# The order of a store and the k rows in the sync engine's queue: a transformer block with local and latent attention

## The diff under test

The sync engine's body issues the twelve transfers of k_st for the next group ahead of the store of the first result of group g-2. Before, they stood behind that store. The second store, the number and size of all transfers, and all waits are the same.

```diff
             def body(g, p):
                 turn_x(g, 0), turn_x(g, 1)
                 if g >= 0:
                     load_rows(g)
-                load_residual(g), turn_y(g, 0), turn_y(g, 1), stack_q(g), store(g, 0), stack_k(g), store(g, 1)
+                load_residual(g), turn_y(g, 0), turn_y(g, 1), stack_q(g), stack_k(g), store(g, 0), store(g, 1)
```

## What the kernel has to compute

```python
x = x + attention(layernorm(x))
x = x + ffn(layernorm(x))

def attention(x):
    q, k, v = split(x @ qkv_w + qkv_b)
    local = softmax(where(allowed, q @ k.T * 32 ** -0.5, NEG)) @ v   # 128 keys before each query
    remote = latent_attention(x) @ rout_w + rout_b                   # 64 pooled chunks of 32 tokens
    gate = sigmoid(local @ gl_w + remote @ gr_w)
    return (gate * local + (1 - gate) * remote) @ out_w + out_b

def ffn(x):
    return x @ int4(kernel) + bias + (x @ a) @ b
```

## Where the time went without the edit

| | before |
|---|---|
| time, median of three runs | 480.75 us (479.06 to 485.45) |
| time of the profiled execution | 481.01 us |
| its span, slowest core | 479.3 us |
| spans of the other cores | 473.7 to 475.9 us |
| TensorE matmuls busy | 391.7 us, 82% |
| VectorE busy | 380.6 us, 79% |
| ScalarE busy | 309.5 us, 65% |
| GpSimd busy | 285.9 us, 60% |
| chain that ended last | PE 47%, ACT 19%, DVE 13%, issue 12%, POOL 5% |
| k_st transfers | 96 of 64 KB, 2.0 us to landing |

### One profiled run, no edit

How to read it: one execution, slowest core, us unless ns; L and a number is a source line. 1 busy time by engine, 2 the same in 40 slices (tenths; PEclk the granted TensorE clock), 3 DMA queues, 4 the chain that set the end, 5 groups by cost and what they waited for, 6 DMA issues and landing times.

```text
span 479.3 us, 11840 instructions; the slowest of 8 cores (473.7 to 479.3 us)
## 1 busy us (share of the span) xinstructions
PE 391.7 (82%) x4337; PEld 279.1 (58%) x4337; DVE 380.6 (79%) x763; ACT 309.5 (65%) x982; POOL 285.9 (60%) x285
## 2 busy tenths in 40 slices
PE   0374988688989998799959995999979998788765
PEld 0363776457747864587538862687549765545432
DVE  4898779979899899687957797788967779959661
ACT  1445389849856984499527972698539964967421
POOL 3985124733866785558626783568555845736852
PEclk9997789679989999899979998899989999979997
DMA  6974302340234222822162213712252222000301
GB/s 175 288 202 134 84 2 66 89 111 2 68 90 113 49 62 73 171 47 67 40 170 68 55 24 97 170 24 67 68 133 45 67 68 90 1 2 1 90 22 67
DMA packets 46026, 39.10 MB, mean 82 GB/s; under 512 B 29952, under 2 KB 30976, under 8 KB 45968
## 3 DMA queue, kind: packets, MB, share of 16 engines
q1 hardware_dynamic: 43872, 38.03, 31.3%
q0 software_dynamic: 544, 0.30, 0.4%
q10 hardware_dynamic: 1552, 0.01, 0.2%
HBM read 15.77 MB, written 4.19 MB: 42 GB/s over the span
## 4 chain that ended last, share of the span: by engine, by line
PE 47%; ACT 19%; DVE 13%; issue 12%; POOL 5%; DMA 2%; SPq 1%; DVEq 0%; ACTq 0%; POOLq 0%
PE wide L563 30%; ACT prob L952 6%; PE ps_pt L594 4%; PE ps_loc L610 3%; PE wide L838 3%; ACT qk_f L980 3%; DMA stage<-L_attn_qkv_w 2%; PE ps_prev L577 2%; ACT prob L943 2%; ACT lat_s L998 2%; DVE prob L1525 2%; DVE qk_s L1618 1%; DVE xin L409 1%; POOL prob L1258 1%; ACT stage L1017 1%
## 5 line engine op out<-in xcount | busy, mean ns | idle before, releaser
L952 ACT ACTIVATE prob<-prob,ebias,scales 128x128 f32<-128x128 f32 x256 | 123.3, 482 | 2.1
L1258 POOL TENSOR_TENSOR prob<-prob,pinv 128x512 f32<-128x512 f32 x64 | 66.8, 1044 | 89.1 <-DVE pinv L1534 88.7
L563 PE MATMUL wide<-xT,wqk 128*128 128x256 f16 x768 | 94.2, 282 | 8.7 <-ACT stage L1017 4.5
L943 ACT ACTIVATE prob<-ps_prev 128x512 f32<-128x512 f32 x60 | 35.4, 591 | 91.3 <-PE ps_prev L580 91.2
L1542 DVE TENSOR_TENSOR prob_t<-ps_pt,sides_t 128x1024 f32<-128x1024 f32 x64 | 77.3, 1208 | 16.1 <-PE ps_pt L594 15.8
L563 PEld LDWEIGHTS wide<-xT,wqk 128*128 128x128 f16 x768 | 76.4, 101 | 20.9 <-issue 5.8
L1525 DVE COPY_PREDICATED prob<-own_mask,ps_own 128x512 f32<-128x512 int32 x64 | 46.3, 724 | 25.3 <-ACT prob L943 23.4
L1191 POOL TENSOR_TENSOR qk_s<-qk_f,qk_s 128x512 f16<-128x512 f32 x32 | 37.4, 1169 | 43.5 <-DVE qk_s L1618 43.5
L563 PE MATMUL wide<-wv,xT 128*128 128x512 f16 x192 | 54.0, 441 | 1.6 <-ACT qk_f L980 1.5
L952 ACT ACTIVATION_READ_ACCUMULATOR prob<-prob,ebias,scales 128x1 f32 x256 | 47.8, 187 | 0.0
L594 PE MATMUL ps_pt<-ident,prob 128*128 128x128 f32 x256 | 41.6, 287 | 5.4 <-POOL prob L1258 4.7
(11 more groups left out here) (248 smaller groups left out, 828.9 us busy)
## 6 DMA issues: line engine op xcount, KB each, us to landing
q_st<-qk_s SPq DMA_DIRECT2D x96, 64.0 KB, 2.0
k_st<-qk_s SPq DMA_DIRECT2D x96, 64.0 KB, 2.0
xin<-L_attn_x SPq DMA_DIRECT2D x8, 512.0 KB, 4.7
stage<-L_attn_x SPq DMA_DIRECT2D x8, 512.0 KB, 4.7
y<-stage SPq DMA_DIRECT2D x16, 256.0 KB, 2.4
stage<-L_attn_qkv_w SPq DMA_DIRECT2D x4, 512.0 KB, 10.3
vals<-L_attn_qkv_w SPq DMA_DIRECT2D x1, 1024.0 KB, 17.1
prob_t<-L_attn_rkv_w SPq DMA_DIRECT2D x1, 512.0 KB, 14.2
```

The source lines that it names most:

```text
L563: mm = pe.matmul(outp, lhs(a, k), rhs(b, k), start=(t == 0), stop=(t == len(terms) - 1))
L943: act.activation(dst, ps_prev[:], ACT.Copy).then_inc(prev_out, 1)
L952: ins = act.activation(prob[:, slot(g, s), h, :], prob[:, slot(g, s), h, :], ACT.Exp, scale=s_exp, bias=ebias[:, s % 2, h:h + 1], accum_ou ...
L1258: pool.tensor_tensor(prob[:, slot(g, s)], prob[:, slot(g, s)], pinv[:, s % 2].unsqueeze(2).to_broadcast([P, HQ, P]), ALU.mult).then_inc(no ...
```

## A guess before measuring

The prediction took TensorE's chain, with its waits for k rows at group boundaries, to set the end. 480.75 less 18.64 us idle gave 462.1, plus about 1.5 given back 463.6; it predicted 463.5 us, range 457 to 471 us.

## On the chip

The edit saved 5.3% of the run time.

| | before | after |
|---|---|---|
| time, median of four runs | 480.82 us (479.06 to 485.45) | 456.22 us (455.29 to 456.79) |
| ratio, 95% interval | | 0.947 (0.940 to 0.954) |
| span of the profiled execution, slowest core | 479.3 us | 455.1 us |
| spans of the other cores | 473.7 to 475.9 us | 451.4 to 454.7 us |
| TensorE matmuls busy | 391.7 us, 82% | 386.1 us, 85% |

On the chip of four of the experiments some cores ran whole groups at a lower granted clock, with any kernel, so the times of the slowest core there (474.9 to 492.5 us) say nothing, and I compare only cores with a mean clock of 0.94 or more; the kernel before had 471.6 to 477.5 us on its eight cores in its one execution there with mean clocks of 0.937 to 0.944.

A forecast was written before the change was run, and what follows sets the result against it.

The forecast's parts named there:

- what made TensorE wait: Group starts: twelve k transfers, issued behind the late first store, could start at 281.95 instead of 288.92 us, removing 18.64 us idle.
- the idle time was on the path that sets the end: Five group boundaries: TensorE's work follows the gaps at once, so all 18.64 us come off, 480.75 to 462.1 us.
- The rival forecast: Groups: VectorE and the ScalarE-GpSimd chain set the pace, four fifths of gaps return, 477 us; within 2% had chance 0.07.
- I count nothing for the clock: Stretch with the longest gap: clock fall to 0.73 may partly vanish or only move; no time counted for it.
- what is given back: Group boundaries: VectorE's older work, about a microsecond where products now start, returns some 0.3 us each, about 1.5 us in all.

## Review

### Why the prediction was right in its path and too small in its size

**Right: what made TensorE wait.** Forecast was that the twelve k transfers stood behind a store whose result came from VectorE late, that they could start some 7 us sooner, and that the idle time ahead of each group's first scores would vanish. Before, TensorE idled 3.55, 5.00, 5.34, 3.53 and 1.22 us at five boundaries of the slowest core, 18.6 us, and at each of them the last k transfer landed 0.1 us ahead of the first scores (at the longest gap 299.66 against 299.75 us); after, it idles at none. With only six of the twelve transfers ahead of the store, the idle stretches on the six cores with a mean clock of 0.94 or more were 0 to 1.4 us.

**Right: the idle time was on the path that sets the end.** The rival forecast, that VectorE or the chain over ScalarE and GpSimd would give most of it back (477 us), fell. Groups 2 to 6 (of 0 to 7) of the slowest core took 49.1, 52.0, 53.9, 50.8 and 47.8 us before, and 45.4, 45.4, 45.5, 45.6 and 44.8 us after, start to start: 27.0 us less in all, more than the idle time.

**Wrong: "I count nothing for the clock".** The prediction saw the granted clock fall to 0.73 in the stretch of the longest gap and gave it no term. This is the row of the kernel before (stretch, busy us of TensorE's matmuls, its weight loads, VectorE, ScalarE and GpSimd, granted clock, DMA share, GB/s):

```profile
294.00:300.00 6.00, 0.66 (x7) 0.45 (x6) 2.14 (x5) 0.00 (x0) 1.54 (x2) 0.73 0.47 126
```

The term was worth 7.8 us on the slowest core. A group has eight steps, counted from the start of one step's scores to the start of the next ones. Behind each of the four longer gaps TensorE ran at 1.2 GHz for part of the group's first step, so that this step took 6.71, 8.20, 6.87 and 6.87 us instead of 5.2 us. With the k rows as late as before and the gaps filled by fifteen products that nobody reads, all these steps took 5.2 us and the kernel fell from 478.73 to 472.88 us, 5.9 us. With the k rows early and TensorE made to idle 3.2 to 6.2 us by another wait, the steps took 6.6 to 8.3 us again. So the idle time itself brought the low clock, and not the loads and turns that run at the same time; the turns and loads of x, put late again by themselves, cost nothing (spans of 451.4 to 454.5 us on four cores, against 451.4 to 455.1 us on the eight cores after the change). The numbers to size the term were in the trace before: the same twelve products of the first step (x with wv) took 3.98 to 5.28 us behind the four gaps, and 2.76 us in the last group behind only 1.22 us of idle time (start us, us, what):

```profile
301.06 3.98 PE L563 MATMUL wide<-wv,xT 128*128 128x512 f16 x12
...
399.92 2.76 PE L563 MATMUL wide<-wv,xT 128*128 128x512 f16 x12
```

The Trainium skill, TensorE: Matmul & The Clock Gate, Part 1, says that a gate sets the array's clock by how busy TensorE has been recently, 1.2 GHz when idle and 2.4 GHz when busy. The traces agree: 0.50 behind the gaps, 1.00 without them. The same section gives 426.7 ns and 215.7 ns from start to start for products of 512 columns at the two levels; twelve of them would be an estimated 5.1 and 2.6 us by that page, and here they took 5.28 us at 0.50 and, after the change, 2.75 us at 1.00.

**Wrong in place: what is given back.** Forecast were 0.3 us at each boundary, 1.5 us in all, for VectorE's older work. At the four full boundaries nothing of that shows. Instead the part behind the last group's start took 83.8 us, against 80.9 us before, 2.9 us more. Of these, 1.0 us is the first step of the last group (5.63 against 4.61 us), where the chain that ended last now runs over VectorE, as the forecast had it for every boundary (start us, us, what):

```profile
371.34 0.58 issue
...
372.09 1.12 DVE prob_t L1542
373.25 0.64 PE ps_loc L610 x16
```

In between, the third step of the group is 0.6 us longer than before and the fifth 1.0 us shorter. Another 1.7 us is a set of eight products near the end, which took 1.89 us at a granted clock of 1.00 before, and 3.60 us at 0.50 after (timeline of before and of after, then the window around the latter):

```profile
451.65 1.89 PE L838 MATMUL ps_prev<-wffn,yT 128*128 128x512 f16 x8
```

```profile
425.57 3.60 PE L838 MATMUL ps_prev<-wffn,yT 128*128 128x512 f16 x8
```

```profile
424.00:429.00 5.00, 4.49 (x18) 1.76 (x16) 1.23 (x2) 2.36 (x4) 4.92 (x5) 0.50 0.01 2
```

So the 1.5 us of the forecast and the 2.9 us measured have only that 1.0 us in common. Both parts are read from the two traces; what brought the low clock at that place was not tried.

**The sum as measured**, on the slowest cores' spans: 18.6 us of idle time and 7.8 us of low clock behind it, with 0.6 us of small differences, make 27.0 us in the groups; less 2.9 us at the end, and with 0.1 us less ahead of group 2, that is the 24.2 us between 479.3 and 455.1 us. The main cause of the outcome is the idle time of TensorE at the group boundaries, which the late issue of the k rows made. Of the 26.4 us that it cost, 18.6 us (about 70%) are the idle time itself and 7.8 us the lower clock that it brought.

### What to carry to other kernels

In a queue that one engine issues in order, put what the busiest engine waits for next ahead of anything that waits for a late result: a store that nobody needs soon cost 18.6 us of idle time by its place alone. Price a gap of TensorE by its length and by the slower products behind it: compare the same line behind a gap and without one, here 3.98 to 5.28 us against 2.76 us. When many small transfers form one operand, count the time to issue them all.

### What the runs showed of the hardware

- The low clock outlasts the gap: behind 5.00 us idle, TensorE was busy all the time from 246 to 252 us at 0.50 before the clock rose again. In the kernel before, on all eight cores, the gaps of 1.1 to 1.3 us, ahead of the last group, had a first step of 4.6 us behind them, and each of the 32 gaps of 3.4 to 5.3 us had a slow one, 6.7 to 8.2 us.
- The length alone does not decide for shorter gaps. With the k rows early and a short wait put in, the step took 6.67 and 8.19 us behind 2.26 and 2.41 us of idle time, and 5.21 us behind 2.73 us. With the gaps filled, the last group's first step took 6.30 us behind 2.33 us of idle time on one core and 4.62 us behind 2.34 us on another.
- Issuing a k transfer took 0.62 to 0.77 us (twelve in 7.47 to 9.29 us), and it landed 2.0 us behind the start of its issue. The Trainium skill, DMA: Bandwidth & Descriptors, section Issuing engines are not separate DMA queues, calls the time to initiate a transfer usually small against the transfer. For one transfer here it is about a third; for twelve in a row the issue is the longer part by far, and that set TensorE's start.
